# Group results by head group, gated sums kept in PSUM bank 7, new places for the stages, and added products on TensorE in the last pair

## The edit

The copy and the scaling of each attention group's result go by block, then head group, then query, and the mask `mask_d` is laid out to match. The gated sum of the scan is written back to bank 7, from which the skip product reads it, so that the next sums in bank 7 wait for `s_yv` and no longer for `s_g`. Most places in `AT` and `LAST_AT` move by one to a few steps. In the last pair, seven stages of TensorE are preceded by 3 to 18 bfloat16 products into bank 5 that nobody reads. Of the places only a part is shown.

```diff
         AT = dict(
-            a_out_tensor=[78, 143], a_out_scalar=[80, 143], s_end_vector=[447, 505],
+            a_out_tensor=[78, 143], a_out_scalar=[81, 145], s_end_vector=[446, 502],
...
-            a_turn_tensor=[6, 10], a_values_tensor=39, a_inverse_tensor=41, s_sum_tensor=6,
+            a_turn_tensor=[6, 10], a_values_tensor=38, a_inverse_tensor=41, s_sum_tensor=6,
...
         LAST_AT = {
             1: dict(
...
-                s_end_vector=[423, 477], f_res_vector=511, f_stats_vector=529, s_root_gpsimd=287,
+                s_end_vector=[417, 477], f_res_vector=511, f_stats_vector=531, s_root_gpsimd=287,
...
         FREE_EXPERTS = [
             137, 142, 145, 151, 152, 154, 159, 191, 195, 200, 202, 206, 209, 216, 220,
-            223, 227, 230, 233, 237, 239, 241, 244,
+            223, 226, 230, 233, 237, 239, 241, 244,
...
             act.wait_ge(a_pv, n + 1)
             if n:
                 act.wait_ge(a_on, n)
-            nc.scalar.activation(ao_raw[:, :], bank[3][:, :], ACT.Copy).then_inc(a_ao, 1)
+            nc.scalar.activation(ao_raw[:, :].rearrange("p (i g t) -> p i g t", g=G, t=QB),
+                                 bank[3][:, :].rearrange("p (i t g) -> p i g t", g=G, t=QB), ACT.Copy).then_inc(a_ao, 1)
 
         def inverses_by(st):
 
...
             if n >= 2 and n % 2 == 0:
                 dve.wait_ge(a_wo, n // 2)
             cols = slice(BPG * QB * (n % 2), BPG * QB * (n % 2 + 1))
-            by_query = "p (t g) -> p t g"
-            nc.vector.tensor_tensor(ao[:, :, cols].rearrange("p g t -> p t g"), ao_raw[:, :].rearrange(by_query, g=G),
-                                    bank[3][:, :].rearrange(by_query, g=G), ALU.mult).then_inc(a_on, 1)
+            by_block = "p (i g t) -> p i g t"
+            nc.vector.tensor_tensor(ao[:, :, cols].rearrange("p g (i t) -> p i g t", t=QB), ao_raw[:, :].rearrange(by_block, g=G, t=QB),
+                                    bank[3][:, :].rearrange(by_block, g=G, t=QB), ALU.mult).then_inc(a_on, 1)
 
 
 
...
                 dve.wait_ge(s_c, copies(p, m))
             nc.vector.tensor_tensor(hb[at % HB], hb[at % HB], c_bank[s][:, :], ALU.mult).then_inc(s_hd, 1)
 
+        SPARE = dict(sum27=12, sum31=18, out=5, back=3, turned=18, mix=4, end=7)
+
+        def spare_tensor(pe, p, at):
+
+            if p == LAST_PAIR:
+                pe.wait_ge(b_y, PAIRS)
+                for k in range(SPARE[at]):
+                    nc.tensor.matmul(bank[5][:, :], b1_w[:, 0:P], ones[:, :], start=True, stop=True)
+
         def s_sum_tensor(pe, p, m):
 
+            if m in (BATCHES - 5, BATCHES - 1):
+                spare_tensor(pe, p, f"sum{m}")
             if m == 3 and p:
-                pe.wait_ge(s_g, 2 * p)
+                pe.wait_ge(s_yv, 2 * p)
             if m == BATCHES // 2 + 3:
-                pe.wait_ge(s_g, 2 * p + 1)
+                pe.wait_ge(s_yv, 2 * p + 1)
             if copies(p, m):
                 pe.wait_ge(s_hd, reads(p, m)[1])
             else:
...
         def s_end_vector(dve, p, h):
             dve.wait_ge(s_zg, 2 * p + h + 1)
             dve.wait_ge(s_y, BATCHES // 4 * p + BATCHES // 8 * (h + 1))
-            nc.vector.scalar_tensor_tensor(z_gate[:, h, :], z_gate[:, h, :], 0.5, bank[7][:, :], ALU.mult, ALU.mult).then_inc(s_g, 1)
+            nc.vector.scalar_tensor_tensor(bank[7][:, :], z_gate[:, h, :], 0.5, bank[7][:, :], ALU.mult, ALU.mult).then_inc(s_g, 1)
             dve.wait_ge(s_g, 2 * p + h + 1)
-            nc.vector.scalar_tensor_tensor(z_gate[:, h, :], x_conv(p, h), d_par[:, h:h + 1], z_gate[:, h, :],
+            nc.vector.scalar_tensor_tensor(z_gate[:, h, :], x_conv(p, h), d_par[:, h:h + 1], bank[7][:, :],
                                            ALU.mult, ALU.add).then_inc(s_yv, 1)
 
 
 
         def f_out_tensor(pe, p):
+            spare_tensor(pe, p, "out")
             pe.wait_ge(s_yv, NH * (p + 1))
             pe.wait_ge(m_a, experts_by(GAP["out"], p))
             if p < PAIRS - 1:
...
             gate_scalar(bank[4], y_x, p, 6 + GA, f_y)
 
         def f_back_tensor(pe, p, st):
+            spare_tensor(pe, p, "back")
             pe.wait_ge(f_y, p + 1)
             if groups_valued(st):
                 pe.wait_ge(a_on, groups_valued(st))
...
             ln_norm_scalar(act, LN_F, x_b[:, p % 2, :, :], p)
 
         def f_turned_tensor(pe, p):
+            spare_tensor(pe, p, "turned")
             pe.wait_ge(f_x3, p + 1)
             pe.wait_ge(a_on, groups_valued(place("f_turned_tensor", p)))
             pe.wait_ge(m_cp, before("m_weights_tensor", place("f_turned_tensor", p)))
...
             ln_out_scalar(act, LN_F, p, 6 + SB, 6 + CB, bank[3], h_x)
 
         def f_mix_tensor(pe, p):
+            spare_tensor(pe, p, "mix")
             pe.wait_ge(f_h, p + 1)
             nc.tensor.matmul(bank[3][:, :], ffn_w[:, :], h_x[:, :], start=True, stop=True).then_inc(f_m, 1)
 
...
             last.then_inc(f_g, 1)
 
         def f_end_tensor(pe, p):
+            spare_tensor(pe, p, "end")
             pe.wait_ge(f_g, p + 1)
             pe.wait_ge(a_y, 2 * before("a_out_tensor", place("f_end_tensor", p), 1))
             back_tensor(y_x, bank[3], f_bk)
...
     w_x = f["L1_attn_W_x"]
 
     ah = np.arange(P)
-    mask_d = ((ah[:, None] % H // (H // G) == np.arange(G * QB)[None, :] % G)
-              & (ah[:, None] // H == np.arange(G * QB)[None, :] // G)).astype(one)
+    mask_d = ((ah[:, None] % H // (H // G) == np.arange(G * QB)[None, :] // QB)
+              & (ah[:, None] // H == np.arange(G * QB)[None, :] % QB)).astype(one)
     sel_r = (ah[:, None] % (H // G) == np.arange(P)[None, :] // 32).astype(one)
     j = np.arange(NG)
     tie = np.tile((j[None, :] < j[:, None]).astype(one).reshape(1, -1), (P, 1))
```

More of the change, by code:

```diff
@@ L288, in build @@
         AT = dict(
-            a_out_tensor=[78, 143], a_out_scalar=[80, 143], s_end_vector=[447, 505],
[L290 to L293, removed]
-            a_turn_tensor=[6, 10], a_values_tensor=39, a_inverse_tensor=41, s_sum_tensor=6,
+            a_out_tensor=[78, 143], a_out_scalar=[81, 145], s_end_vector=[446, 502],
+            a_spread_sync=[[-29, -39, -11, 5], [26, 30, 47, 65]], a_scatter_sync=[[-26, 10], [41,
+            70]], x_a_sync=-104, x_res_sync=80, a_store_sync=-32, m_store_sync=186, m_fetch_sync=-6,
+            s_rows_sync=363, s_rows_in_sync=[376, 387, 383, 395], s_store_sync=[368, 379],
+            s_fetch_sync=-13, f_store_sync=575, m_gate_tensor=1, m_up_tensor=5, m_down_tensor=11,
+            a_turn_tensor=[6, 10], a_values_tensor=38, a_inverse_tensor=41, s_sum_tensor=6,
             a_turned_tensor=-45, a_keys_tensor=-40, a_values_in_tensor=-35, a_query_tensor=-32,
@@ L297, in build @@
             m_weights_tensor=189, m_back_tensor=325, s_turned_tensor=341, s_in_x_tensor=[347, 357],
-            s_step_tensor=[365, 366], s_rows_tensor=364, s_in_z_tensor=[388, 397], f_out_tensor=508,
-            f_back_tensor=511, f_turned_tensor=574, f_mix_tensor=576, s_decay_scalar=-1,
+            s_step_tensor=[365, 368], s_rows_tensor=363, s_in_z_tensor=[388, 397], f_out_tensor=507,
+            f_back_tensor=510, f_turned_tensor=574, f_mix_tensor=576, s_decay_scalar=-1,
             m_tanh_scalar=3, a_turn_scalar=[8, 12], a_exp_scalar=[3, 4], a_values_scalar=40,
@@ L301, in build @@
             a_norm_scalar=-49, a_turned_scalar=-44, a_keys_scalar=-39, a_values_in_scalar=-33,
[L302 to L305, removed]
+            a_query_scalar=-31, b_norm_scalar=158, b_turned_scalar=161, m_logits_scalar=163,
@@ L306, in build @@
+            m_weights_scalar=189, m_end_scalar=323, s_norm_scalar=333, s_turned_scalar=340,
+            s_conv_scalar=[353, 361], s_step_scalar=[367, 367], s_rows_scalar=367, s_z_scalar=[389,
+            398], f_out_scalar=509, f_turned_scalar=574, f_norm_scalar=542, f_mix_scalar=576,
             s_scan_vector=1, a_max_vector=[2, 3], m_up_vector=6, m_silu_vector=3,
-            a_inverse_vector=35, a_scale_vector=44, a_stats_vector=-95, a_end_vector=149,
-            b_stats_vector=152, m_route_vector=[172, 174, 176, 177, 177, 178, 178, 179, 179, 180,
@@ L309, in build @@
-            181, 182, 183, 185, 185, 186, 187, 187, 187, 188], m_end_vector=326, s_stats_vector=326,
-            s_conv_vector=[[348, 348, 350, 352], [361, 361, 361, 361]], s_silu_vector=[356, 363],
-            s_zgate_vector=[390, 399], f_res_vector=510, f_stats_vector=511, f_end_vector=578,
+            a_inverse_vector=35, a_scale_vector=44, a_stats_vector=-94, a_end_vector=149,
+            b_stats_vector=150, m_route_vector=[172, 173, 174, 174, 176, 178, 178, 178, 179, 180,
+            180, 182, 183, 185, 185, 186, 187, 188, 188, 188], m_end_vector=326, s_stats_vector=329,
@@ L312, in build @@
+            s_conv_vector=[[348, 349, 350, 352], [358, 361, 361, 361]], s_silu_vector=[356, 363],
+            s_zgate_vector=[389, 400], f_res_vector=511, f_stats_vector=512, f_end_vector=578,
```

(72 more changed lines are left out.)

## What the kernel has to compute

```python
h = _layernorm(x) * (1 + ca) + sa
x = x + ga * _L0_attn_ref(h, ...)     # 16 heads of 8, 4 key/value groups, relative bias, softmax
h = _layernorm(x) * (1 + cb) + sb
x = x + gb * _L0_ffn_ref(h, ...)      # 16 experts, all computed, weighted by a top-4 gate
h = _layernorm(x) * (1 + ca) + sa
x = x + ga * _L1_attn_ref(h, ...)     # selective scan
h = _layernorm(x) * (1 + cb) + sb
x = x + gb * _L1_ffn_ref(h, ...)      # tanh(h @ W @ A1 @ A2 + bias)
```

```python
out = jnp.einsum('bhqk,bhkd->bhqd', attn, v)          # softmax's division is applied to this result
out = out.transpose(0, 2, 1, 3).reshape(B, T, D)
return out @ Wo.T
...
_, h = jax.lax.associative_scan(comb, (dA, dBx), axis=1)
y = jnp.einsum('btdn,btn->btd', h, C_ssm)             # 256 channels d, 16 states n
y = y * silu(z) + D_param * x_conv
out = jnp.einsum('btd,ed->bte', y, W_out)
```

## Baseline

| what | value |
|---|---|
| time, median of 3 runs | 2375.01 us (2369.48 to 2380.74) |
| the profiled execution's own time | 2379.51 us |
| its span in the trace | 2377.7 us |
| TensorE matmul busy | 2021.9 us (85%) |
| VectorE busy | 1844.5 us (78%) |
| ScalarE busy | 1618.9 us (68%) |
| GpSimd busy | 1602.3 us (67%) |
| TensorE's granted clock, mean | 0.956 |

### One profiled run, no edit

The page is one execution under the profiler, slowest core; times in us unless marked ns, Lnnn a source line. Parts: engine busy times, 40 slices in busy tenths (PEclk is TensorE's granted clock), DMA queues, the critical chain, the costliest instruction groups (busy, mean ns, idle before and its releaser), DMA issues. The chain is left out here.

```text
span 2377.7 us, 41007 instructions
## 1 busy us (share of the span) xinstructions
PE 2021.9 (85%) x11637; PEld 954.3 (40%) x11772; DVE 1844.5 (78%) x3195; ACT 1618.9 (68%) x4159; POOL 1602.3 (67%) x1369
## 2 busy tenths in 40 slices
PE   4779998989999999989899899989898998868443
PEld 2445444444444444444444444444444443323110
DVE  2544678787887878797888878887888877778986
ACT  3666767777777778677787778677777776544452
POOL 1011249696987869696977869696978868677653
PEclk9889999999999999999999999999999999989655
DMA  6645478777868787877868787777778686445451
GB/s 143 110 75 90 93 161 158 164 150 155 171 113 186 152 171 134 163 158 161 157 131 182 142 180 144 155 152 169 143 145 182 128 178 124 113 107 152 115 146 50
DMA packets 534922, 338.93 MB, mean 143 GB/s; under 512 B 353801, under 2 KB 453225, under 8 KB 534249
## 3 DMA queue, kind: packets, MB, share of 16 engines
q1 hardware_dynamic: 534700, 336.30, 68.8%
HBM read 242.36 MB, written 26.74 MB: 113 GB/s over the span
## 5 line engine op out<-in xcount | busy, mean ns | idle before, releaser
L1363 POOL TENSOR_TENSOR work<-work,bc 128x512 f32<-128x512 f32 x512 | 648.9, 1275 | 123.2 <-PE bank L1399 73.6
L1369 DVE TENSOR_TENSOR_SCAN work<-bank,work 128x512 f32<-128x512 f32 x512 | 621.4, 1214 | 127.1 <-ACT bank L1352 101.2
L1376 POOL TENSOR_TENSOR work<-work,bc 128x512 f32<-128x512 f32 x436 | 562.6, 1295 | 104.1 <-DVE work L1369 103.3
L1095 POOL TENSOR_TENSOR zh<-zh,w_bc 128x512 f32<-128x512 f32 x256 | 326.5, 1275 | 379.4 <-DVE zh L1088 372.6
L1352 ACT ACTIVATE bank<-work,neg_a 128x510 f32<-128x510 f32 x512 | 354.5, 693 | 252.8 <-DVE work L1369 235.4
L731 ACT ACTIVATE probs<-bank,nmax 128x256 f32<-128x256 f32 x1024 | 478.2, 481 | 23.9 <-DVE nmax L721 23.2
L721 DVE TENSOR_REDUCE nmax<-bank 128x2 f32<-128x512 f32 x512 | 333.3, 675 | 107.9 <-PE bank L713 107.9
L749 ACT ACTIVATE probs_t<-bank 128x512 f32<-128x512 f32 x512 | 307.3, 600 | 125.1 <-PE bank L775 88.9
L741 PEld LDWEIGHTS bank<-ident,probs 128*128 128x128 f32 x2048 | 250.8, 143 | 266.3 <-issue 193.6
L713 PE MATMUL bank<-ke,q_all 64*64 64x256 f32 x4096 | 288.3, 398 | 67.6 <-DVE zh L1088 47.1
L741 PE MATMUL bank<-ident,probs 128*128 128x128 f32 x2048 | 317.2, 278 | 17.0 <-ACT probs_t L749 16.0
(11 more groups left out here) (170 smaller groups left out, 2261.7 us busy)
## 6 DMA issues: line engine op xcount, KB each, us to landing
work<-dt_rows SPq DMA_DIRECT2D x256, 512.0 KB, 6.5
ke<-low SPq DMA_DIRECT2D x256, 256.0 KB, 5.4
w_bc<-w_rows_d SPq DMA_DIRECT2D x256, 256.0 KB, 5.5
q_all<-q_rows SPq DMA_DIRECT2D x1024, 8.0 KB
bc<-bc_rows SPq DMA_DIRECT2D x64, 256.0 KB, 9.5
x_in<-in_x SPq DMA_DIRECT2D x32, 256.0 KB, 4.8
dt_rows<-step SPq DMA_DIRECT2D x16, 512.0 KB, 3.0
dt_rows<-step SPq DMA_DIRECT2D x32, 256.0 KB, 6.4
```

What stands on the lines that cost most here:

```text
L1095: nc.gpsimd.tensor_tensor(zh[:, n % 3, :], zh[:, n % 3, :], w_bc[:, n % WB, :], ALU.mult).then_inc(m_p, 1)
L1363: nc.gpsimd.tensor_tensor(hb[at % HB], ring[n % RING][:, 1, :], bc[:, s, :], ALU.mult).then_inc(s_dbx, 1)
L1369: nc.vector.tensor_tensor_scan(hb[at % HB], decay_bank(p, m)[:, :], hb[at % HB], 0.0, ALU.mult, ALU.add).then_inc(s_h, 1)
L1376: nc.gpsimd.tensor_tensor(hb[at % HB], hb[at % HB], bc[:, SG + batch(m)[2], :], ALU.mult).then_inc(s_hc, 1)
```

## Expected

The prediction took TensorE to bound the steady pairs and VectorE's scan the stretch before the drain's clock-bound serial part. 2375 less 16 (shorter products) less 3 (spare products) gave 2356 us; it forecast 2357, between 2339 and 2373 us.

## Timing with the edit

The kernel needs nearly the same time, 0.38% less.

| what | before | after |
|---|---|---|
| time, median of 7 runs each | 2377.43 us | 2365.34 us |
| ratio of the times, 95% interval | | 0.9962 (0.9946 to 0.9978) |
| the profiled execution's own time | 2379.51 us | 2364.83 us |
| its span in the trace | 2377.7 us | 2363.0 us |
| VectorE busy | 1844.5 us | 1804.3 us |

The ratio is worth 9.0 us (0.0038 of 2377), with an interval of 5 to 13 us.

The account below looks back on a forecast made before the run.

Parts of the forecast that it names:

- The new places I count as nothing: Moved stage places in the pairs: predicted to change the time by nothing, together with bank 7's longer hold.
- How much of VectorE's saving reaches the end: Steady pairs: of some 42 us less VectorE work, about 2.6 us a pair, 40% reaches the period, about 16 us.
- held bank 7 longer: Bank 7, kept for the skip product's PSUM operand: its longer hold was predicted to cost nothing.
- The premise: Steady pairs: TensorE is fullest, 1188.47 of 1296 us; VectorE savings count only as they shorten TensorE's waits, about 12 of each 144 us.
- Durations of the two products: VectorE: scaling from 1058 to about 700 ns, 64 times, 23 us; skip product from 1296 to 676 ns, 32 times, 19 us.
- The added products: Last 38 us: spare TensorE products lift the clock from 0.54, shortening the serial part by roughly 4 us; counted as 3 us.
- The fear that 18 of them need 7.0 us: Gap of 6.62 us before the layer norm's transposes: 18 spare products at up to 390 ns could just overrun it.
- The strongest way to the other side: Shorter products only lengthen VectorE's idle time, places cost 0.6 us a pair, spare products delay the end 3 us: 2387 us; no separate chance.

## Review

### Why the prediction was wrong

The prediction was 19 us less: 16 us from shorter VectorE products, nothing from the new places, 3 us from added TensorE products. (Its sum gives 2356 us and its last line 2357.) Measured were 9.0 us less. Two steps failed, the places counted as nothing and the share of VectorE's saving that reaches the end; they took away some 6 us each.

**The main cause.** The whole change takes 9.0 us off 2377 (ratio 0.9962). The shorter VectorE products alone, with every place as before, take off 10.0 us. With shorter products and new places together the gain is only 4.3 us: the new places take back 5.7 us, give or take 4.4, and by themselves they made the kernel 3.8 us slower (0.7 to 6.9). The products added on TensorE in the last pair take off 4.3 us by themselves, and 4.3 + 4.3 = 8.6 us is close to the measured 9.0, so the parts add up. Inside the new places two effects oppose each other. In the steady pairs they cost about 15 us, give or take 6: with the steady places put back and the rest of the change kept, the kernel takes 23.8 us less than before. In the last four pairs they gain: the stretch from the last group's inverse to the last product behind the scan falls from 278.6 to 272.5 us with the new places alone.

**"The new places I count as nothing": a term without a reason, and the first step that failed.** It left out a loss of 5.7 us net and 15 us in the steady pairs. One suspect can be seen in the diff: the second step product moved from step 366 to 368 on TensorE while ScalarE's softplus on it moved from 369 to 367, so the consumer's turn comes before the producer's. ScalarE's wait for it grew from 7.2 to 18.5 us over ten pairs, the next expert's gate product waits 8.7 us there for ScalarE, and VectorE's wait for the tanh behind it rose from 15.1 to 46.7 us. With these two places put back all three waits fell (to 7.2, 0.9 and 23.9 us), yet the kernel took 14.0 us less than before instead of 9.0: a third of the 15, and the intervals overlap, so even that share is not secured. A wait that grows need not be what the kernel pays for. Most of the loss was not traced to single places and stays open. GpSimd's wait for the rows' DMA goes along with it, 30.9 us before, 60.8 in the changed kernel, 67.2 with the two places back and 38.0 with all steady places back; whether it is the cause was not tested.

**How much of VectorE's saving reaches the end: the second step that failed.** The forecast took 40%, 16 us, and no row stood behind the 40%. The shorter products alone gave 10.0 us (6.9 to 12.8), a quarter of the 39 us saved. They freed some 6 us of GpSimd besides, and held bank 7 longer, which was counted as nothing and not tested by itself. The premise was that TensorE, busiest with 1188 of 1296 us, bounds the steady pairs, and that VectorE counts only through TensorE's waits. But with the experts' bias products left out of the kernel before, about 31 us of TensorE's work, the time fell by 9.7 us only (5.9 to 13.6). The engines hand work to each other in fixed order, and a microsecond taken from VectorE was worth about 0.25 us, one taken from TensorE about 0.3.

**Durations of the two products: the sum right, its parts less so.** The forecast was 1058 to about 700 ns for the scaling and 1296 to 676 for the skip product, 42 us together. They take 680 and 748 ns: the first was a little better, the second 72 ns worse, and four of the 32 skip products had been fast before, which makes 39 us. For the scattered write the Trainium skill, SBUF — State Buffer, section "Door 1: The DMA port swizzle", says that accesses which stay in one 16-byte line run at full bandwidth and each crossing to a new line pays. The trace agrees in direction: each element on a line of its own 1058 ns, runs of eight 680 ns.

**The added products: right in mechanism, and in size within the noise.** The forecast was 3 us through a higher clock; alone they gave 4.3 us (1.0 to 7.6), and the drain, the stretch behind VectorE's last product of the scan, fell from 27.0 to 24.5 us, or to 23.6 in the whole change. The granted clock of the last 23 us is 0.93 where it was 0.54, and the out projection takes 1.98 instead of 3.78 us. The fear that 18 of them need 7.0 us came from a row that gave 390 ns for one; that is its duration and not its price, as products overlap: in the steady pairs the next one starts 0.23 us behind it. Back to back at the full clock they take 0.225 us each, 4.05 us in a gap of 6.62.

**The strongest way to the other side**, 2387 us, joined three things: shorter products that only lengthen VectorE's idle time, places that break a wait pattern at 0.6 us a pair, and added products that delay the end. Only the second came: 15 us over the twelve steady pairs, about 1.2 us a pair, with the gains of the other two parts beside it. The measured 2365 us lie within the stated 2339 to 2373 us because that range was wide, not because its terms held.

### What to carry to other kernels

Where several engines run in a fixed order, price a saving by taking a known amount away from each engine once: here a microsecond of TensorE and one of VectorE were worth 0.3 and 0.25 us, in spite of busy shares of 92% and 84%. Read that amount from the start of one stage to the start of the next, not from the duration of a record. Time each group of moved stages apart from the edits that it comes with: here the change is worth 0.4%, and with the old places in the steady pairs it is worth 1.0%. In such a diff a consumer whose turn now comes before its producer's is a thing to try first, but try it: here undoing it removed the wait and at most a part of the loss.

### What the runs showed of the hardware

- The skip product with both operands in SBUF took between 752 and 1732 ns before, for one form and size. Of its 32 runs, the 28 that began while a GpSimd product was running took 1.27 us or more, and the four beside an idle GpSimd took 0.75. VectorE and then GpSimd, kernel before, at the end and in a steady pair:

```profile
2285.69 0.75 DVE L1408 SCALAR_TENSOR_TENSOR z_gate<-x_slots,d_par,z_gate 128x512 f32<-128x512 f32 x1
```

```profile
2286.97 1.26 POOL L1363 TENSOR_TENSOR work<-work,bc 128x512 f32<-128x512 f32 x1 [3.33 <-DMA work<-dt_rows]
```

```profile
1250.64 1.27 DVE L1408 SCALAR_TENSOR_TENSOR z_gate<-x_slots,d_par,z_gate 128x512 f32<-128x512 f32 x1
```

```profile
1250.09 1.27 POOL L1095 TENSOR_TENSOR zh<-zh,w_bc 128x512 f32<-128x512 f32 x1 [7.23 <-DVE zh L1088]
```

  With one operand in PSUM all 32 took 747 to 748 ns. So what the move to PSUM bought was freedom from GpSimd, and nothing where GpSimd is idle. The Trainium skill, SBUF — State Buffer, section "SBUF: two separate sides", says that a VectorE instruction with two SBUF inputs and a GpSimd one that reads SBUF exclude each other for a whole instruction. The trace agrees nearly: the steady one starts at 1250.64 while a GpSimd product runs until 1251.36, ends 0.55 us after it, and takes 0.52 us more than the undisturbed one.
- The wait went both ways. In 14 places a second GpSimd product followed the first without a pause while the skip product was still under way, and it took 1.71 to 1.72 us instead of 1.27. One of them, kernel before:

```profile
1187.99 1.27 DVE L1408 SCALAR_TENSOR_TENSOR z_gate<-x_slots,d_par,z_gate 128x512 f32<-128x512 f32 x1
```

```profile
1188.67 1.71 POOL L1376 TENSOR_TENSOR work<-work,bc 128x512 f32<-128x512 f32 x1
```

  That is some 6 us of GpSimd, and its busy time fell from 1602.3 to 1596.1 us with the shorter products alone.
- 67 bfloat16 products that nobody reads lifted the granted clock of the drain from 0.56 to 0.86 with the added products alone and to 0.93 in the whole change: mostly the level of 2.4 GHz, where it had been near that of 1.2 GHz. TensorE had been busy for 10.7 of 27.0 us, behind a gap of 5.48 and with one of 6.62; now it was busy for 15.4 of 23.6 us, and its longest gap was 2.73.
- In the attention stretch the same program took 1999.3 and 2008.3 us in two profiled executions: a difference of one trace from one trace under 10 us says nothing here.
